# A graph layer in one launch: layer norm of the first panel moved from GpSimd to VectorE, h stored panel by panel, last stores on two queues

**Profiler page.** How to read it: one execution, slowest core, us unless ns; L and a number is a source line. 1 busy time by engine, 2 the same in 40 slices (tenths; PEclk the granted TensorE clock), 3 DMA queues, 4 the chain that set the end, 5 groups by cost and what they waited for, 6 DMA issues and landing times.

```text
span 1708.5 us, 27973 instructions
## 1 busy us (share of the span) xinstructions
PE 1643.8 (96%) x7936; PEld 1342.4 (79%) x7936; DVE 1306.6 (76%) x2312; ACT 1291.2 (76%) x4153; POOL 1367.2 (80%) x1158
## 2 busy tenths in 40 slices
PE   5678899999999999999999999999999999999998
PEld 4446788888888888888888888888888888888887
DVE  5665677787787877778787777877777787777787
ACT  4656677787778777787777777787877877787774
POOL 6888687888878788887878888787888878788785
PEclk9998999999999999999999999999999999999999
DMA  9897999999998999989899998999989899998995
GB/s 269 244 266 217 329 274 287 288 276 281 278 296 274 285 298 270 286 275 289 284 275 306 266 289 273 286 299 258 312 268 283 274 291 294 266 301 269 301 300 144
DMA packets 369370, 474.94 MB, mean 278 GB/s; under 512 B 29248, under 2 KB 229184, under 8 KB 369216
## 3 DMA queue, kind: packets, MB, share of 16 engines
q1 hardware_dynamic: 356304, 460.70, 89.6%
q10 hardware_dynamic: 12912, 12.46, 2.5%
HBM read 456.52 MB, written 16.52 MB: 277 GB/s over the span
## 4 chain that ended last, share of the span: by engine, by line
PE 90%; POOL 5%; DVE 2%; SPq 1%; issue 1%; DMA 1%; ACT 1%; DVEq 0%; POOLq 0%; ACTq 0%
PE out L617 13%; PE out L619 13%; PE out L618 13%; PE col_t L531 9%; PE out2a L595 7%; PE out2b L595 7%; PE out2a L601 7%; PE out2a L598 7%; PE out2b L601 7%; PE out2b L598 6%; POOL acc L482 3%; POOL row_lo L491 2%; PE proj L560 1%; PE proj L545 1%; DVE col_lo L918 1%
## 5 line engine op out<-in xcount | busy, mean ns | idle before, releaser
L918 DVE TENSOR_TENSOR col_lo<-col_t,col_hi 128x512 fp32r<-128x512 f32 x1024 | 699.0, 683 | 372.4 <-ACT col_hi L718 369.9
L491 POOL TENSOR_TENSOR row_lo<-quad_nat,row_hi 128x512 fp32r<-128x512 f32 x640 | 817.1, 1300 | 201.9 <-ACT row_hi L704 200.8
L718 ACT ACTIVATE col_hi<-col_t 128x512 fp32r<-128x512 f32 x1024 | 606.2, 592 | 337.9 <-PE col_t L531 327.0
L491 POOL TENSOR_TENSOR row_lo<-plain_nat,row_hi 128x512 fp32r<-128x512 f32 x384 | 491.6, 1300 | 111.3 <-ACT row_hi L704 110.9
L904 DVE STREAM_TRANSPOSE col_t<-squares 128x512 f32<-128x512 f32 x640 | 456.1, 713 | 8.6 <-DMA squares<-in_adj 8.6
L617 PE MATMUL out<-col_hi,h_hi 128*128 128x512 f32 x1024 | 437.2, 427 | 7.5 <-ACT out_sb L691 4.3
L531 PE MATMUL col_t<-ident,plain_nat 128*128 128x128 f32 x1536 | 419.3, 274 | 15.4 <-DMA plain_nat<-in_adj 15.4
L704 ACT ACTIVATE row_hi<-quad_nat 128x512 fp32r<-128x512 f32 x640 | 400.9, 626 | 7.0 <-PE out2a L601 3.4
L619 PE MATMUL out<-col_hi,h_lo 128*128 128x512 f32 x1024 | 405.3, 396 | 0.0
L618 PE MATMUL out<-col_lo,h_hi 128*128 128x512 f32 x1024 | 401.3, 392 | 0.0
L531 PEld LDWEIGHTS col_t<-ident,plain_nat 128*128 128x128 f32 x1536 | 246.6, 161 | 30.5 <-issue 12.3
(11 more groups left out here) (69 smaller groups left out, 1308.5 us busy)
## 6 DMA issues: line engine op xcount, KB each, us to landing
squares<-in_adj SPq DMA_DIRECT2D x1280, 128.0 KB, 4.2
quad_nat<-in_adj SPq DMA_DIRECT2D x160, 1024.0 KB, 6.7
plain_nat<-in_adj SPq DMA_DIRECT2D x96, 1024.0 KB, 8.5
rows<-in_x ACTq DMA_DIRECT2D x16, 256.0 KB, 3.4
hp_hi<-h_hi_rows SPq DMA_DIRECT2D x15, 256.0 KB, 3.6
hp_lo<-h_lo_rows SPq DMA_DIRECT2D x15, 256.0 KB, 4.4
y_rows<-rows ACTq DMA_DIRECT2D x15, 256.0 KB, 4.7
acc<-in_x SPq DMA_DIRECT2D x40, 64.0 KB, 4.7
```

Source lines behind the costliest of these rows:

```text
L491: nc.gpsimd.tensor_tensor(row_lo[:, k % RING, :], row_tile(p, k), row_hi[:, k % RING, :].bitcast(F32), ALU.subtract).then_inc(row_lo_done, 1)
L718: nc.scalar.activation(col_hi[:, slot, :], col_t[k % RING][:, :], ACT.Copy, accum_out=colsum[:, t, p % 2:p % 2 + 1]).then_inc(col_hi_done, 1)
L918: nc.vector.tensor_tensor(col_lo[:, slot, :], col_t[k % RING][:, :], col_hi[:, slot, :].bitcast(F32), ALU.subtract).then_inc(col_lo_done, 1)
```

**Starting point.**

| | us |
|---|---|
| median of 3 runs (lowest to highest) | 1709.03 (1707.74 to 1709.16) |
| the profiled execution | 1710.26, its span 1708.5 |
| PE busy over the span | 1643.8 (96%) |
| PE busy in 30 to 40, 75 to 90, 200 to 300 us | 6.92 of 10, 11.42 of 15, 99.91 of 100 |
| DMA share and GB/s in 200 to 300 us | 0.96, 288 |
| DMA share and GB/s in 105 to 130, 160 to 170, 170 to 180 us | 0.81 and 239, 1.04 and 296, 1.09 and 296 |
| VectorE wait for the squares, once, after 170 us | 8.6 |

**Computes.**

```python
h = jnp.maximum(_layernorm(x, axis=-1), 0.0)          # x: 8192 x 128, fp32
def _message(X, A, W):                                 # A: 8192 x 8192, fp32
    deg = jnp.sum(A, axis=1, keepdims=True)
    A_norm = A / jnp.where(deg > 0, deg, 1.0)
    return A_norm @ X @ W
x = x + _message(h, adj, W_in) + _message(h, adj.T, W_out)
```

**Modification.** In the first panel the normalisation (x - mean) * rstd moves from GpSimd (a tensor_scalar with both scalars in SBUF) to VectorE (a scalar_tensor_tensor with the mean and the broadcast rstd in PSUM). The copy of the mean to SBUF is gone. Only chunk 0 of h is made before the units; the second chunk's layer norm runs in units 0 to 3, and the windows after it start at other units. The adjacency block 0 is loaded ahead of the second chunk of x, and the later x loads are moved. The stores of h, before spread over the first panel, are issued for each panel in the panel before it. On TensorE the four transposes of a plain unit, before interleaved with the out2 products, follow them as a group. At the end the stores of the tail chunks but the first are issued by the sync engine's queue instead of ScalarE's.

```diff
--- before.py
+++ after.py
@@ -70,8 +70,7 @@
     AHEAD = 2
     LAST = PANELS - 1
     WINDOWS = [[0], [1]] + [[c, c + 1] for c in range(2, BLOCKS, 2)]
-    WINDOW_START = {2: -1}
-    WINDOW_START.update({w: Q * WINDOWS[w][0] - 10 for w in range(3, len(WINDOWS))})
+    WINDOW_START = {2: -2, 3: 4, 4: 12, 5: 20, 6: 27, 7: 36, 8: 43}
     PLAIN_REGIONS, QUAD_REGIONS = (0, 4, 7), (1, 2, 3, 5, 6)
     REGION_AFTER = {0: 0, 2: 1, 5: 2, 8: 3, 11: 4}
     FIRST_REGION_AFTER = {1: 0, 3: 1, 6: 2, 8: 3, 11: 4}
@@ -163,6 +162,13 @@
         region, half = QUAD_REGIONS[chunk[1] // 2], chunk[1] % 2
         return rows_of.rearrange("(g a m s) d -> g a s m d", a=Q, m=2 * Q, s=S)[region, a][:, Q * half:Q * half + Q, :]
 
+    def chunk_of(block):
+
+        kind, regions = ("plain", PLAIN_REGIONS) if block // 2 in PLAIN_REGIONS else ("quad", QUAD_REGIONS)
+        return kind, 2 * regions.index(block // 2) + block % 2
+
+    STORED_FOR = {p: whole(chunk_of(p)) if plain(chunk_of(p)) or p % 2 == 0 else [] for p in range(1, PANELS)}
+
     def place(chunk):
 
         return Q * chunk[1] + (0 if plain(chunk) else PLAIN_TILES)
@@ -222,9 +228,8 @@
         std = out1_sb[:, TILES:2 * TILES]
         rstd = proj[:, 4 * TILES:5 * TILES]
         stats = proj[:, 5 * TILES:5 * TILES + 12 * Q].rearrange("p (t v) -> p t v", v=6)
-        mean = out1_sb[:, 2 * TILES:3 * TILES]
-        newton_rstd = out1_sb[:, 3 * TILES:4 * TILES]
-        newton = out1_sb[:, 4 * TILES:4 * TILES + 2 * Q]
+        newton = out1_sb[:, 2 * TILES:2 * TILES + 2 * Q]
+        newton_rstd = proj[:, 6 * TILES:7 * TILES]
 
 
         x_loaded = [sem(f"x_loaded{g}") for g in range(len(WINDOWS))]
@@ -245,7 +250,6 @@
         h_hi_done = sem("h_hi_done")
         h_done = sem("h_done")
         h_stored = sem("h_stored")
-        first_hp_stored = sem("first_hp_stored")
         hp_loaded = [sem("hp_loaded0"), sem("hp_loaded1")]
         transposed = sem("transposed")
         col_t_done = sem("col_t_done")
@@ -278,7 +282,13 @@
         def first_panel(p):
             return p == 0
 
-        NORM = 5
+        NORM = 4
+
+        def window_steps(w, k):
+
+            if w == 1:
+                return {0: [0, 1], 1: [4, 5, 6, 7], 2: [8], 3: [9]}.get(k, [])
+            return list(range(1 - WINDOW_START[w])) if k == 0 else [k - WINDOW_START[w]] if k >= WINDOW_START[w] else []
 
         def window_tiles(w):
 
@@ -361,25 +371,22 @@
                         for a in range(Q):
                             sp.dma_start(tiles[S * a:S * a + S], quad_rows(x, chunk, a)).then_inc(x_loaded[w], 16)
 
-            def store_h(c):
-
-                chunk = CHUNKS[c]
-                stored = first_hp_stored if block_of(chunk) == 1 else h_stored
-                sp.wait_ge(h_done, c + 1)
-                for half, rows_of in ((h_hi, h_hi_rows), (h_lo, h_lo_rows)):
-                    tiles = half[:, Q * c:Q * c + Q, :].bitcast(F32)
-                    if plain(chunk):
-                        sp.dma_start(plain_rows(rows_of, chunk), tiles).then_inc(stored, 16)
-                    else:
-                        for a in range(Q):
-                            sp.dma_start(quad_rows(rows_of, chunk, a), tiles[S * a:S * a + S]).then_inc(stored, 16)
+            def store_h(p):
+
+                for chunk in STORED_FOR[p]:
+                    c = CHUNKS.index(chunk)
+                    sp.wait_ge(h_done, c + 1)
+                    for half, rows_of in ((h_hi, h_hi_rows), (h_lo, h_lo_rows)):
+                        tiles = half[:, Q * c:Q * c + Q, :].bitcast(F32)
+                        if plain(chunk):
+                            sp.dma_start(plain_rows(rows_of, chunk), tiles).then_inc(h_stored, 16)
+                        else:
+                            for a in range(Q):
+                                sp.dma_start(quad_rows(rows_of, chunk, a), tiles[S * a:S * a + S]).then_inc(h_stored, 16)
 
             def load_hp(p):
 
-                if p == 1:
-                    sp.wait_ge(first_hp_stored, 16 * 2)
-                if p == 2:
-                    sp.wait_ge(h_stored, 16 * 2 * (sum(transfers(c) for c in CHUNKS) - 1))
+                sp.wait_ge(h_stored, 16 * 2 * sum(transfers(c) for turn in range(1, p + 1) for c in STORED_FOR[turn]))
                 wait(sp, row_used, UNITS * (p - 1))
                 for half, rows_of in ((hp_hi, h_hi_rows), (hp_lo, h_lo_rows)):
                     sp.dma_start(half[:, p % 2].bitcast(F32), panel_rows(rows_of, p)).then_inc(hp_loaded[p % 2], 16)
@@ -434,36 +441,48 @@
                         sp.dma_start(y_tile(chunk)[S * a:S * a + S], quad_rows(y_rows, chunk, a)
                                       ).then_inc(y_sem(chunk), 16)
 
+            def store_tail(chunk):
+
+                sp.wait_ge(cols_added, FINISH_ORDER.index(chunk) + 1)
+                if plain(chunk):
+                    sp.dma_start(plain_rows(out, chunk), out_tile(chunk)).then_inc(out_stored, 16)
+                else:
+                    for part in range(Q):
+                        sp.dma_start(quad_rows(out, chunk, part), out_tile(chunk)[S * part:S * part + S]
+                                      ).then_inc(out_stored, 16)
+
             load_x(0)
-            load_x(1)
             for b in range(BLOCKS):
                 load_block(0, b)
+                if b == 0:
+                    load_x(1)
+                    load_x(2)
                 if b in (1, 2, 3):
-                    load_x(b + 1)
-                if b in (4, 6, 8, 10):
-                    load_x(b // 2 + 3)
+                    load_x(b + 2)
+                if b in (5, 6, 8):
+                    load_x({5: 6, 6: 7, 8: 8}[b])
                 if b in FIRST_REGION_AFTER:
                     load_region(0, FIRST_REGION_AFTER[b])
-                if b % 2 == 1 and b > 1:
-                    store_h(b - 3)
-                    store_h(b - 2)
-                if b == Q * 2:
+                if b == Q:
+                    store_h(1)
+                if b == 2 * Q:
                     load_hp(1)
             for p in range(1, PANELS):
                 for b in range(BLOCKS):
                     load_block(p, b)
                     if b in REGION_AFTER:
                         load_region(p, REGION_AFTER[b])
-                    if p == 1 and b == 1:
-                        store_h(BLOCKS - 2)
-                        store_h(BLOCKS - 1)
-                    if b == Q * 2 and p < LAST:
+                    if b == Q and p < LAST:
+                        store_h(p + 1)
+                    if b == 2 * Q and p < LAST:
                         load_hp(p + 1)
                     if p == LAST and b - 1 in FINISHED_IN:
                         load_y(FINISHED_IN[b - 1])
             load_y(FINISHED_IN[BLOCKS - 1])
             for chunk in TAIL:
                 load_y(chunk)
+            for chunk in TAIL[1:]:
+                store_tail(chunk)
 
 
         @block.gpsimd
@@ -473,28 +492,12 @@
             nc.gpsimd.affine_select(out=ident[:, :], in_=ident[:, :], compare_op=ALU.not_equal, fill=1.0, base=0,
                                     pattern=[[-1, P]], channel_multiplier=1).then_inc(ident_ready, 1)
 
-            def normalise(c, tiles):
-
-                w = next(w for w in range(len(WINDOWS)) if c in WINDOWS[w])
-                pool.wait_ge(norm_step, NORM * w + NORM)
-                for q in tiles:
-                    t, tile = Q * c + q, place(CHUNKS[c]) + q
-                    last = nc.gpsimd.tensor_scalar(x_sb[:, tile, :], x_sb[:, tile, :], mean[:, t:t + 1], newton_rstd[:, t:t + 1],
-                                                   ALU.subtract, ALU.mult)
-                if Q - 1 in tiles:
-                    last.then_inc(norm_done, 1)
-
             def split_units(p):
                 for k in range(UNITS):
 
                     pool.wait_ge(row_hi_done, UNITS * p + k + 1)
                     nc.gpsimd.tensor_tensor(row_lo[:, k % RING, :], row_tile(p, k), row_hi[:, k % RING, :].bitcast(F32),
                                             ALU.subtract).then_inc(row_lo_done, 1)
-                    if first_panel(p):
-                        for w, start in WINDOW_START.items():
-                            if 0 <= k - start - 5 < Q:
-                                c, half = WINDOWS[w][(k - start - 5) // 2], (k - start - 5) % 2
-                                normalise(c, range(2 * half, 2 * half + 2))
                     if p == LAST and k % Q == 0 and k // Q in FINISHED_IN:
                         column_degrees(FINISHED_IN[k // Q])
 
@@ -514,8 +517,6 @@
                 nc.gpsimd.tensor_tensor(col_safe[:, tiles], col_safe[:, tiles], col_unit[:, tiles],
                                         ALU.add).then_inc(col_safe_done, 1)
 
-            normalise(0, range(Q))
-            normalise(1, range(Q))
             for p in range(PANELS):
                 split_units(p)
             for chunk in TAIL + [KEPT]:
@@ -576,7 +577,6 @@
```

(94 more changed lines are left out.)

**Predicted.** The prediction took GpSimd to bound the first panel, VectorE after the change, and TensorE the later panels. Gains of 14 (first panel), 9 (entry to the second) and 1.5 us (end), about 25, gave 1684 us, range 1671 to 1698.

**After the run.** Faster: a run takes 0.57% less time than it did.

The changed kernel took 1699.11 us (median of 4 runs, 1698.0 to 1701.47) against 1709.1 us (median of 4, 1707.74 to 1710.63): a ratio of 0.9943, with a 95% interval from 0.9926 to 0.9960. It is 10 us faster, where 25 were forecast.

What follows compares the result with a forecast made beforehand.

Steps and rivals of the forecast that it cites:

- the stores cost nothing in the later panels: Later panels: the h stores return as 0.5 MB a panel under a bound TensorE, costing nothing while loads stay ahead.
- The strongest rival: VectorE holds the first panel at today's length; 0.5 MB more delays each of 14 panels 1.8 us: 1733 us; slower 0.03.
- GpSimd bound the first panel: First panel: GpSimd's 64 row subtractions and 64 normalisations are 138 us; the change takes 51 us of normalisation away.
- VectorE becomes the bound: First panel: VectorE, with about 19 us of normalisations, reaches about 130 us, ScalarE close behind at about 122 us.
- The sum for the first panel: First panel ends near 152 instead of 166 us, 14 gained; 9 of 18.7 us back in the entry to the second.
- grouping the transposes changes no duration: Plain units on TensorE: moving the four transposes together changes nothing, each adding about 0.12 us either way.
- The end: Kernel end: the last store is issued 1.7 us after VectorE is done; two queues win 1.5 us.

**Why the prediction was wrong: the direction held, one term was taken as free.**

The main cause of the outcome is the burst of stores. The changed kernel issues the sixteen 64 KB stores of a region of h in one place of the load queue, after block 4 of five panels. They hold that queue for 8.5 us, the adjacency blocks behind them arrive late, and the five panels take 514.6 us instead of 501.8. With the same sixteen stores split over four places the five panels took 501.5 us, all fourteen 1403.0 instead of 1417.2, and the launch 1684.15 us instead of 1699.11. So 14 to 15 us of the win were given back by the placement of transfers whose bytes cost nothing.

- **That the stores cost nothing in the later panels is the step that failed.** The prediction put this term at zero "while loads stay ahead", from 0.5 MB a panel under a bound TensorE, and didn't check whether the loads do stay ahead; the fourteen panels measured 12.2 us more. The stores come as 1 MB at once in five panels, and what counts is the time to issue them on an in-order queue that loads into two buffers for each kind of block. The 16 transfers could be counted in the diff (two chunks, two halves, four quads), and their issue time stood in the trace of before: about 0.5 us each, four in 2 us, and one burst of sixteen from 169.4 to 177.7 us.
- **The strongest rival had the wrong mechanism.** It priced bandwidth, 1.8 us in each of 14 panels, 25 us in all. With four stores of 256 KB in place of sixteen of 64 KB, the same bytes, the five panels took 503.8 us; with twelve transfers of 2 KB added, 508.7. The bytes explain none of it and the issues at least 4.9 of the 10.8 us between four stores and sixteen.
- **That GpSimd bound the first panel and that moving the normalisation frees it was right; that VectorE becomes the bound was right only in part.** GpSimd had 47% of the chain up to 166 us. The 64 normalisations took the forecast 19 us on VectorE (19.1) and freed GpSimd of 51; GpSimd then waited for ScalarE, and VectorE was busy for 123.4 of the first 147 us. But in the chain up to there the load queue has the most, 22% in its issues and 23% in landing loads, beside 24% in VectorE's four largest groups. With the stores spread, giving the normalisation back to GpSimd moved the end of the first panel from 146.8 to 157.9 us and the launch from 1684.15 to 1698.96 (ratios to their own runs of before: 0.9852 and 0.9936).
- **The sum for the first panel was near, its split was not, and that is in part luck.** The prediction had 14 us up to the panel's end from the normalisation and 9 in the entry to the second panel from the store move, 23 together; measured were 165.9 - 146.7 = 19.2 and 18.7 - (162.8 - 146.7) = 2.6, together 21.8. By cause, up to the first projection, the normalisation is worth 11.3 us (taken back alone, 173.9 against 162.6) and the store move 11.0, both give or take the 4 us by which profiles with the same work in the first panel differ. With all of the change but the store move, the panel ended at 155.9 us and the first projection started at 173.8: the move wins 9.2 us within the panel and only 1.8 in the entry. The prediction had the 8 MB as a burden on the squares of the second panel; they were one on the first panel's own loads. The entry still has a wait of 5.4 us for the squares (8.6 before), with no h stores ahead of them. After some 6 us of waiting, TensorE's products took 0.43 us each up to 160.9 us, at the lower of its two clock levels (1.2 GHz; mean granted clock 0.69 in 150 to 160 us), and 0.23 from then on, at 2.4 GHz. The kernel before shows the same after its own wait (0.67 in 170 to 180 us), so the entry wins about the difference of the waits.
- **That grouping the transposes changes no duration was off by a little.** With the stores spread, the later panels take 100.1 to 100.2 us with grouped transposes and 100.3 to 100.4 with interleaved ones: about 0.2 us in each of 14, 3 us in all.
- **The end was right.** From the last panel's projection to the end of the span 8.6 us became 6.7, 1.9 won where 1.5 were forecast: the last store is issued 0.03 us after VectorE's last addition instead of 1.75, with eight stores ahead of it on the other queue.

The sum as it was: 21.8 us won up to the second panel, 12.2 lost over the next fourteen panels (12.8 in the five, less 0.6 in the others), 0.1 won in the last panel and 1.9 at the end: 11.6 us between the two spans, 1708.5 and 1696.9. With the stores spread the launch took the forecast 1684 us, but not by the forecast's terms: 22.0 us up to the second panel, 2.0 in the fourteen panels, where none were forecast, 0.3 in the last and 1.9 at the end.

The Trainium skill, in "DMA: Bandwidth & Descriptors", section "Rules for kernel authors", advises to coalesce many small transfers into a large one, and says of spreading DMAs over several engines that "it only saves sequencer issue time". The runs agree: going from sixteen issues to four took 10.8 us off the five panels, and with the second queue the last store was issued 1.7 us sooner after VectorE's last addition. But neither was needed in the panels, where the same sixteen issues in four places took the loss away.

What stays open: the profiled executions of the kernels with four stores and with twelve tiny ones reached the first projection at 159.4 and 158.3 us, and the one with interleaved transposes at 160.0, the changed kernel and the one with spread stores at 162.8 and 162.6, though VectorE, ScalarE and GpSimd have the same work in their first panels. So the readings above rest on panel times, and launch medians are trusted to some 3 us only. Why panel 1 keeps 101.3 us with four large stores, and why the step from twelve tiny and four large transfers to sixteen of 64 KB costs 5.9 us, wasn't tried further.

**What to carry to other kernels.**

Before moving transfers to where "the DMA has room", count the issues, multiply by the issue time in the trace (here 0.4 to 0.55 us each), and compare the burst with the lead that the loads behind it in the same in-order queue have. Look at the chain for that queue: here it already had much of the first panel once GpSimd was relieved. If a deferral is worth it, issue the transfers a few at a time between loads: here the same sixteen stores, in five panels, cost 12.8 us in one group and nothing in four. And when a change moves the time less than it should, tabulate the period of the steady part: a loss in five of fourteen panels points straight at what only those five do.

**What the runs showed of the hardware.**

A transfer of 2 KB took 0.38 to 0.41 us of its queue to issue, one of 64 KB 0.44 to 0.46 and one of 256 KB 0.4 to 0.6 in the medians: in these runs issue time hardly depends on the bytes. VectorE's h_lo operation, with two SBUF operands of 128x512, took 825 ns in the first panel of before and 1016 ns in that of the changed kernel, beside GpSimd's row_lo, which went from 1377 to 1316 ns; no run settles why.
